# Two-layer RWKV kernel: layer norms with tokens on partitions, three products delivered by token, loops written out

## What was changed

Both layer norms work on tiles with 112 tokens on the partitions and two sequences of 512 channels on the free axis. VectorE takes statistics with bn_stats and bn_aggr, and works out two factors per token; ScalarE applies them; TensorE transposes the result into ps_x (eight transposes per norm), from where ScalarE's affine step writes the channel layout. The matmuls with the 1/512 matrix and ScalarE's squares are gone. The output, receptance and value products take the activations as the stationary operand and the weights as the moving one, 512 columns at a time, and leave tokens on partitions, so that residual, gating and store have that layout too; x_in, x_mid and out are laid out by token. Two small tiles are aliased elsewhere (tdt now lies in v_x, ostd in osum), kk gets a tile of its own, the pieces of each engine stand in a new order, and the hardware loops are written out as plain Python loops.

```diff
-        sq_a = xm[1]
+        xx = xm[1]
...
+        tdt = v_x[0:DD, 0:N]
...
-            def norm_sums(ps, src):
-                for c in range(CH):
-                    mm = nc.tensor.matmul(ps[:, 0:N], mean_w, cols(src, c), start=(c == 0), stop=(c == CH - 1))
-                return mm
...
+            def product_by_token(w, src, signal, free):
+                for b in range(NB):
+                    free(b)
+                    for c in range(CH):
+                        mm = nc.tensor.matmul(ps_x[0:T, b, 0:E], seq_cols(src, c, b), w[:, c, :],
+                                              start=(c == 0), stop=(c == CH - 1))
+                    mm.then_inc(signal, 1)
+            def turn(src, signal, free):
+                for h in range(2):
+                    free(h)
+                    for c in range(2 * h, 2 * h + 2):
+                        for b in range(NB):
+                            mm = nc.tensor.transpose(chunk(ps_x, c)[:, b * T:(b + 1) * T],
+                                                     src[0:T, b * E + c * P:b * E + (c + 1) * P], ident[0:T, 0:T])
+                    mm.then_inc(signal, 1)
+            def a_turn_mm(s):
+                pe.wait_ge(a_normed, nth(2, s, 2))
+                turn(x_a, a_turned, lambda h: after(pe, (s - 1, rec_ready, 2, h + 1)))
+            def c_turn_mm(s):
+                pe.wait_ge(c_normed, nth(2, s, 2))
+                turn(xn_c, c_turned, lambda h: after(pe, (s + 2, gate_ready, 2, h + 1), (s, wo_kept, 2, h + 1)))
...
+                free = lambda h: after(pe, (s - 3, xc_ready, 2, h + 1), (s - 1, gate_ready, 2, h + 1), (s, xa_ready, 2, h + 1))
+                free(0)
...
-                product(wo, o_ch, wo_done, lambda h: after(pe, (s + 2, rec_ready, 2, h + 1), (s - 1, fv_kept, 2, h + 1)))
-            def c_mean_mm(s):
-                pe.wait_ge(x1_ready, nth(1, s, 1))
-                after(pe, (s + 3, a_std, 1, 1), (s + 2, mix_read, MIX, MIX), (s - 1, c_std, 1, 1))
-                norm_sums(ps_m[:, 1, :], x1).then_inc(c_mean, 1)
-            def c_var_mm(s):
-                pe.wait_ge(c_squared, nth(1, s, 1))
-                after(pe, (s + 3, mix_read, MIX, 1))
-                norm_sums(ps_m[:, 1, :], xk).then_inc(c_var, 1)
+                product_by_token(wo, o_ch, wo_done, lambda h: after(pe, (s + 3, xa_ready, 2, h + 1), (s + 2, rec_ready, 2, h + 1), (s - 1, fv_kept, 2, h + 1)))
...
-                do(a_mean_mm, s + 2)
                 do(receptance_mm, s + 1)
+                do(a_turn_mm, s + 2)
                 do(sum_mm, s, 3)
-                do(a_var_mm, s + 2)
                 do(wo_mm, s - 1)
+                do(lora_mm, s + 2)
                 do(sum_mm, s, 4)
                 do(bonus_mm, s)
+                do(mix_mm, s + 2, 0)
                 do(gate_mm, s + 1)
                 do(sum_mm, s, 5)
-                do(c_mean_mm, s - 1)
-                do(lora_mm, s + 2)
-                do(mix_mm, s + 2, 0)
-                do(c_var_mm, s - 1)
-                do(sum_mm, s, 6)
+                do(c_turn_mm, s - 1)
                 do(mix_mm, s + 2, 1)
                 do(decay_mm, s + 2)
+                do(sum_mm, s, 6)
                 do(mix_mm, s + 2, 2)
                 do(sum_mm, s, 7)
...
-            with pe.Fori(0, LOOP_PAIRS) as k:
-                for n in range(2):
-                    slot(Step(k, 2, LOOP_FROM + n))
+            for s in range(FIRST_SLOT, LAST_SLOT + 1):
...
-            def a_centre(s):
-                dve.wait_ge(a_mean, nth(1, s, 1))
-                earlier(dve, s, 1, xa_ready, 1, 1)
-                after(dve, (s - 4, fv_done, 2, 2))
-                tt(by_row(xn_a), by_row(x_a), over_chunks(ps_m[:, 0, 0:N]), ALU.subtract).then_inc(a_centred, 1)
-            def a_reciprocal(s):
-                dve.wait_ge(a_std, nth(1, s, 1))
-                nc.vector.reciprocal(std_a[:, :], std_a[:, :]).then_inc(a_rstd, 1)
-            def a_norm(s):
...
+            def statistics(s, src, stat, mv, stats, var):
+                for b in range(NB):
+                    nc.vector.bn_stats(stat[0:T, b, :], tokens(src, b)).then_inc(stats, 1)
+                for b in range(NB):
+                    dve.wait_ge(stats, nth(2, s, b + 1))
+                    nc.vector.bn_aggr(mv[0:T, b, :], stat[0:T, b, :]).then_inc(var, 1)
+            def factors(s, std, mv, sd, rs, nm, rstd, scaled):
+                dve.wait_ge(std, nth(1, s, 1))
+                nc.vector.reciprocal(rs[0:T, :, 0], sd[0:T, :, 0]).then_inc(rstd, 1)
+                dve.wait_ge(rstd, nth(1, s, 1))
+                stt(out=nm[0:T, :, 0], in0=mv[0:T, :, 0], scalar=-1.0, in1=rs[0:T, :, 0], op0=ALU.mult, op1=ALU.mult).then_inc(scaled, 1)
+            def a_statistics(s):
+                dve.wait_ge(x_loaded, nth(16, s, 16))
+                statistics(s, x_a, stat_a, mv_a, a_stats, a_var)
+            def a_factors(s):
+                factors(s, a_std, mv_a, sd_a, rs_a, nm_a, a_rstd, a_scaled)
+            def c_statistics(s):
+                dve.wait_ge(x1_ready, nth(1, s, 1))
+                statistics(s, x1, stat_c, mv_c, c_stats, c_var)
+            def c_factors(s):
+                factors(s, c_std, mv_c, sd_c, rs_c, nm_c, c_rstd, c_scaled)
...
+                tt(tokens(x1), tokens(x1), tokens(xn_c), ALU.add).then_inc(x1_ready, 1)
...
+                do(a_statistics, s + 2)
                 do(read, s, 2)
                 do(scan, s, 3)
...
+                do(a_factors, s + 2)
                 do(read, s, 5)
...
-                do(a_centre, s + 2)
                 do(bonus_value, s)
                 do(read, s, 7)
                 do(scan, s, 8)
...
+                do(a_shift, s + 2)
                 do(read, s, 9)
                 do(scan, s, 10)
-                do(a_norm, s + 2)
+                do(lora_in_add, s + 2)
                 do(read, s, 10)
                 do(scan, s, 11)
+                do(c_residual, s - 1)
+                do(c_statistics, s - 1)
                 do(read, s, 11)
                 do(scan, s, 12)
-                do(a_shift, s + 2)
-                do(c_residual, s - 1)
+                do(mix_mul, s + 2, 0)
                 do(read, s, 12)
                 do(scan, s, 13)
-                do(lora_in_add, s + 2)
-                do(c_centre, s - 1)
+                do(mix_add, s + 2, 0)
+                do(c_factors, s - 1)
                 do(read, s, 13)
                 do(scan, s, 14)
+                do(mix_mul, s + 2, 1)
                 do(read, s, 14)
...
-                do(c_reciprocal, s - 1)
-                do(c_norm, s - 1)
-                do(mix_mul, s + 2, 1)
+                do(mix_add, s + 2, 1)
...
-            def a_square(s):
-                act.wait_ge(a_centred, nth(1, s, 1))
-                earlier(act, s, 1, r_done, 2, 2)
-                act_on(sq_a[:, :], xn_a[:, :], ACT.Square).then_inc(a_squared, 1)
             def a_deviation(s):
-                act.wait_ge(a_var, nth(1, s, 1))
-                act_on(std_a[:, :], ps_m[:, 1, 0:N], ACT.Sqrt, bias=eps[:, 0:1]).then_inc(a_std, 1)
+                act.wait_ge(a_var, nth(2, s, 2))
+                act_on(sd_a[0:T, :, 0], mv_a[0:T, :, 1], ACT.Sqrt, bias=eps[0:T, 0:1]).then_inc(a_std, 1)
+            def a_normalise(s):
+                act.wait_ge(a_scaled, nth(1, s, 1))
+                for b in range(NB):
+                    act_on(tokens(x_a, b), tokens(x_a, b), ACT.Identity, scale=rs_a[0:T, b, 0:1], bias=nm_a[0:T, b, 0:1]).then_inc(a_normed, 1)
             def a_affine(s):
-                act.wait_ge(a_normed, nth(1, s, 1))
                 act.wait_ge(pa_in, 16 * (layer(s) + 1))
                 act.wait_ge(att_loaded, nth(16, s, 16))
                 earlier(act, s, 1, xm_ready, MIX, MIX)
                 act_on(xa[:, :, 0], att_st[:, :], ACT.Copy)
...
+                for h in range(2):
+                    act.wait_ge(a_turned, nth(2, s, h + 1))
+                    for c in range(2 * h, 2 * h + 2):
+                        ins = act_on(now(xa, c), by_seq(chunk(ps_x, c)), ACT.Identity, scale=pa[:, LN1_W, c:c + 1],
...
+            def keep_tokens(s, done, dst, f, signal, **kw):
+                for b in range(NB):
+                    act.wait_ge(done, nth(2, s, b + 1))
+                    act_on(tokens(dst, b), ps_x[0:T, b, 0:E], f, **kw).then_inc(signal, 1)
             def wo_keep(s):
-                earlier(act, s, 1, fr_done, 2, 2)
-                keep(s, wo_done, lambda h: part(xr, h), ACT.Copy, wo_kept)
-            def c_square(s):
-                act.wait_ge(c_centred, nth(1, s, 1))
-                earlier(act, s, 1, gated, 1, 1)
-                act_on(xk[:, :], xn_c[:, :], ACT.Square).then_inc(c_squared, 1)
...
+                do(key_parts, s - 2)
                 do(spread, s, 0)
-                do(c_affine, s - 2)
-                do(key_parts, s - 2)
                 do(decay_out, s + 1)
+                do(key_keep, s + 1)
                 do(receptance_parts, s - 2)
```

(103 more changed lines are left out.)

104 lines of the change are left out of this document (44 added, 60 removed).

## What the kernel has to compute

```python
xa = ln(x, ln1_w, ln1_b)
sx = concat([state[:, 1:2] - xa[:, :1], xa[:, :-1] - xa[:, 1:]], axis=1)
xxx = tanh((xa + sx * maa_x) @ maa_w1).reshape(b, l, 5, 32)
xxx = einsum('blfd,fde->blfe', xxx, maa_w2)
xk, xw, xv, xr, xg = xa + sx * (maa_stack + xxx)          # five mixes
w = exp(-exp(time_decay + tanh(xw @ td_w1) @ td_w2))
r, k, v, g = xr @ Wr.T, xk @ Wk.T, xv @ Wv.T, silu(xg @ Wg.T)
for t in tokens:                                          # per head, state s is 16 x 16
    a = k_t[:, None] * v_t[None, :]
    out_t = r_t @ (u * a + s)
    s = a + w_t[:, None] * s
x1 = x + ((groupnorm(out) * gn_w + gn_b) * g) @ Wo.T
xc = ln(x1, ln2_w, ln2_b)
sx2 = concat([state[:, 0:1] - xc[:, :1], xc[:, :-1] - xc[:, 1:]], axis=1)
rr = sigmoid((xc + sx2 * ffn_maa_r) @ Wfr.T)
kk = square(relu((xc + sx2 * ffn_maa_k) @ Wfk.T))
return x1 + rr * (kk @ Wfv.T)
```

## The kernel as it stood

| | before |
|---|---|
| time, median of 3 runs | 1568.61 us (1566.66 to 1568.82) |
| the profiled execution | 1572.91 us, its span 1571.1 us |
| granted TensorE clock, mean | 0.958 |
| TensorE busy | 1339.8 us (85%) |
| VectorE busy | 1343.0 us (85%) |
| ScalarE busy | 634.0 us (40%), 94 table loads among it |
| GpSimd busy | 580.1 us (37%) |
| chain that ended last | PE 40%, DVE 36%, issue 15%, ACT 6% |

### One profiled run, no edit

One profiled execution on the slowest core, in us unless ns is written; L12 is line 12 of the kernel. 1 busy time (PEld: TensorE's weight loads), 2 busy tenths in 40 slices (PEclk: granted clock), 3 DMA queues, 4 the chain that ended last, 5 costly groups with the idle time before them and its releaser, 6 DMA issues.

```text
span 1571.1 us, 22951 instructions
## 1 busy us (share of the span) xinstructions
PE 1339.8 (85%) x8384; PEld 1166.0 (74%) x8384; DVE 1343.0 (85%) x1027; ACT 634.0 (40%) x1182; POOL 580.1 (37%) x516
## 2 busy tenths in 40 slices
PE   4887878989898997989899897989889898976576
PEld 3865667968697886969788786968779696965375
DVE  2269799999989999899989999898989999998921
ACT  2312235353354544344453535335353533534233
POOL 0035343343344343343434334343433343454300
PEclk9998989999999999999999999999999999998788
DMA  7235463636546364765536383553636354464210
GB/s 305 78 101 152 106 171 81 174 108 156 141 118 166 101 172 116 234 182 145 159 102 203 79 254 103 134 159 99 176 82 166 107 143 141 118 171 134 85 47 12
DMA packets 257431, 215.28 MB, mean 137 GB/s; under 512 B 107184, under 2 KB 240432, under 8 KB 255024
## 3 DMA queue, kind: packets, MB, share of 16 engines
q1 hardware_dynamic: 205104, 191.81, 42.8%
q10 hardware_dynamic: 52224, 22.02, 5.5%
HBM read 177.05 MB, written 36.70 MB: 136 GB/s over the span
## 4 chain that ended last, share of the span: by engine, by line
PE 40%; DVE 36%; issue 15%; ACT 6%; ACTq 1%; DMA 1%; DVEq 0%; SPq 0%
PE ps_x L496 22%; DVE ring L730 15%; DVE ring L737 8%; PE ps_m L529 5%; PE ps_m L514 5%; PE ps_m L487 3%; DVE xm L717 3%; PE ps_w L579 2%; PE ps_x L538 2%; DVE std_a L688 1%; DVE xm L702 1%; PE ps_x L545 1%; ACT L904 1%; DVE x L790 1%; ACTq L989 1%
## 5 line engine op out<-in xcount | busy, mean ns | idle before, releaser
L477 POOL TENSOR_TENSOR ring<-key,v_rep 128x888 f32<-128x888 f32 x256 | 531.2, 2075 | 30.1 <-DMA v_rep<-v_chan 29.8
L730 DVE TENSOR_TENSOR_SCAN ring<-ps_d,ring 128x896 f32<-128x896 f32 x256 | 514.9, 2011 | 20.9 <-ACT ps_d L904 20.9
L475 POOL COPY ring<-s 128x8 f32<-128x8 f32 x256 | 60.9, 238 | 870.9 <-DVE ring L737 823.3
L737 DVE TENSOR_TENSOR ring<-ring,rec 128x896 f32<-128x896 f32 x256 | 285.0, 1113 | 1.4
L579 PE MATMUL ps_w<-ring,con 128*32 128x224 f32 x2048 | 127.4, 368 | 42.2 <-DVE ring L737 42.2
L904 ACT ACT_TABLE_LOAD x94 | 120.6, 1283 | 89.6 <-PE ps_x L496 46.8
L529 PE MATMUL ps_m<-lor,lora 128*128 128x224 f32 x640 | 139.1, 360 | 12.7 <-ACT lor L904 10.1
L529 PEld LDWEIGHTS ps_m<-lor,lora 128*128 128x128 f32 x640 | 117.2, 190 | 29.5 <-ACT lor L904 16.6
L717 DVE TENSOR_TENSOR xm<-ps_m,sx 128x896 f32<-128x896 f32 x80 | 85.8, 1073 | 56.3 <-PE ps_m L529 56.3
L496 PE MATMUL ps_x<-xk,w_fk 128*128 128x224 f32 x512 | 106.8, 370 | 26.7 <-DVE xk L807 25.7
L496 PEld LDWEIGHTS ps_x<-xk,w_fk 128*128 128x128 f32 x512 | 101.0, 200 | 33.0 <-DVE xk L807 30.5
(11 more groups left out here) (82 smaller groups left out, 2040.5 us busy)
## 6 DMA issues: line engine op xcount, KB each, us to landing
v_rep<-v_chan SPq DMA_DIRECT2D x1024, 112.0 KB, 2.7
v_chan<-v_x ACTq DMA_DIRECT2D x16, 448.0 KB, 3.3
v_head<-v_x ACTq DMA_DIRECT2D x32, 224.0 KB, 5.1
v_bh<-v_head SPq DMA_DIRECT2D x16, 448.0 KB, 4.1
g_mid<-gate ACTq DMA_DIRECT2D x16, 448.0 KB, 3.0
gate<-g_mid SPq DMA_DIRECT2D x16, 448.0 KB, 3.7
o_head<-o_bh SPq DMA_DIRECT2D x16, 448.0 KB, 2.6
o_ch<-o_head SPq DMA_DIRECT2D x16, 448.0 KB
```

Source lines behind the costliest of these rows:

```text
L475: nc.gpsimd.tensor_copy(tile_of(i)[:, :, :, 0], s0[p][:, :, b, jp * PAIR:(jp + 1) * PAIR]).then_inc(kv_done, 1)
L477: nc.gpsimd.tensor_tensor(tile_of(i)[:, :, :, 1:T], over_pair(key[p], b, 0, T - 1), v_rep[:, n % VRING].rearrange("p q (j t) -> p q j t", ...
L730: nc.vector.tensor_tensor_scan(state, decay, state, 0.0, ALU.mult, ALU.add).then_inc(scanned, 1)
L737: tt(tile_of(i), tile_of(i), over_pair(rec[parity(s)], i // PER_SEQ, 0, T), ALU.mult).then_inc(read_done, 1)
```

## Measured

The kernel now needs 7.2% more time.

| | before | after |
|---|---|---|
| time, median | 1567.6 us (4 runs in this comparison) | 1680.1 us (1679.2 to 1681.9, 4 runs) |
| ratio | 1 | 1.0719, 95% interval 1.0701 to 1.0738 |
| span of the profiled execution | 1571.1 us | 1677.3 us |
| start of the first scan of VectorE | 96.5 us | 83.0 us |
| start of the last scan | 1482.2 us | 1594.1 us |

The change made the kernel 7.2% slower; the forecast was 2.4% faster. The two ends of the launch are 13.5 and 5.7 us shorter, as meant. The middle, 16 slots from the first to the last scan, grew from 1385.7 to 1511.1 us, by 125.4 us, or 7.8 us a slot: 125.4 - 13.5 - 5.7 = 106.2 us, the whole difference of the spans.

What follows compares the result with a forecast made beforehand. The prediction took TensorE and VectorE as almost equally loaded, TensorE becoming the tighter: 2 us a slot, 32 in all, plus some 6 at the ends, 1568.6 - 38, about 1531 us, range 1492 to 1568.

Steps and rivals of the forecast that it cites:

- TensorE and VectorE are almost equally loaded and take turns: Slot of about 87 us: 79 to 80 us TensorE work, 81 to 83 VectorE; gain on one alone soon capped.
- The saving of work on VectorE: Both norms lose centring, reciprocal and scaling, statistics passes are added: net about -3.8 us a step, 60 us over 16.
- a pass over 512 elements: VectorE's four added statistics passes, estimated at 512/896 of a pass, 0.61 us each.
- the tiny operations of both norms: Small operations added on VectorE, about 1 us a step.
- the widening from 896 to 1024 elements: Four VectorE passes cover more elements than before, adding some 0.5 us a step.
- The saving of work on TensorE: Norm sums go, products and transposes cost more: net -1.8 us a step, 29 us in all.
- the three products delivered by token: On TensorE, 8 matmuls of 512 columns take 8/7 of 6.4 us; three products add 2.7 us a step.
- the transposes: Sixteen on TensorE, 112 columns each, at half a matmul's 0.4 us, add 3.2 us a step.
- the norm sums: Four groups on TensorE of 31.8 us at most disappear, saving 7.7 us a step.
- The written-out loops: Written-out and looped slots are equally long in the profile, so writing out the loops was given no gain.
- The step that failed: Both engines' savings together yield about 2 us a slot, 32 in all, plus some 6 in first and last slots.
- The way to a slower time that was named: Transposes use ps_x: two more TensorE waits for ScalarE a slot, 2 us each; about 1600 us; slower's chance 0.12.

## Afterwards

### Why the prediction was wrong

The measured time is 1680.1 us where 1531 was forecast with a range of 1492 to 1568, and the change made the kernel slower instead of faster.

The main cause is the order in which the change lists the pieces of VectorE. It works out the factors of the second norm behind the first mix multiplication, a read-out, a scan and the mix addition. That is 5.3 us of work, and it cannot start before the product that stands last ahead of the second norm's transposes in TensorE's list, the gate product, has ended. The transposes wait for the factors by way of ScalarE, and everything behind them in TensorE's list waits too. TensorE stood idle 128 us in the launch there, 8 us in nearly each slot, and restarted at the lower clock. With the factors alone moved ahead of the multiplication, the idle time was 13 us and the kernel took 1569.5 us instead of 1680.1.

The second cause is the place of the gate product in TensorE's list, which the change moved behind the low-rank product and the first mix: with it ahead of them again, and the factors first, the kernel took 1498.2 us, because the gate product fills TensorE's wait for the low-rank product's input (53 us before the move, 7 after). With the gate product moved and the factors left where the change had them the kernel took 1617.5 us, and the idle time ahead of the transposes was unchanged: the multiplication then waited for its own mix product, which stands right ahead of the transposes as well. So neither order is a consequence of the other.

Point by point:

- That TensorE and VectorE are almost equally loaded and take turns was right, and it holds in the fast arrangement (factors first, gate product early): 77.9 and 78.0 us of work in a slot of 84.
- The saving of work on VectorE was forecast as 60 us and measured as 1343.0 - 1274.0 = 69. The terms that were named come to 57: a pass over 512 elements took 0.68 us, not the 0.61 estimated, and the tiny operations of both norms 1.25 us a step, not 1; the widening from 896 to 1024 elements affects three passes, not four, and costs 0.4 us a step. Most of the rest is passes that the change was not meant to touch and that ran shorter, the read-out multiplications (278.8 us instead of 285.0) and the token shift (18.0 instead of 22.5).
- The saving of work on TensorE was forecast as 29 us. Its terms were close: the three products delivered by token take 119.2 + 113.7 + 112.5 = 345.4 us instead of 304.9, 2.5 us more a step where 2.7 was forecast; the transposes take 46 us instead of the 124 of the norm sums, where 51 was forecast. That is -37 us. Measured, TensorE was busy 9.6 us longer, where products and mixes behind the idle times ran at the lower clock (the key product 129.6 us instead of 106.8, the mixes 153.8 instead of 139.1); in the arrangement that took 1498.2 us its busy time is 1303.4 us, 36 less than before.
- The written-out loops were given nothing, as written-out and looped slots looked equally long. Nearly right: the kernel before with only its loops written out took 1559.4 us, a ratio of 0.9935.
- The step that failed is the one that gave about 2 us a slot, 32 in all, and 6 at the ends. It took the saving of work of each engine for a saving of the slot, with the waits between the lists left as they were, though the change reorders all the lists. The ends gave 19 us, and each slot became 7.8 us longer. With both orders put right the slots give 46 us and the ends 26, what the written-out loops give (8 us) among it.
- The way to a slower time that was named was TensorE waiting for ScalarE to empty ps_x, at 2 us a round, a figure that no row of the kernel before gave (with the 6 us at the ends its terms add up to 1595 us, not 1600). It had the right place and direction and the wrong cause. With the gate product copied out of ps_x ahead of the second norm's scaling, TensorE still waited 101 us for the scaling, and the kernel took 1668.7 us, 11.5 less than the changed kernel. With the factors first the idle time ahead of these transposes was 13 us, with ps_x handed over as often as before. The wait that was named does show once the larger ones are gone: in the arrangement that took 1498.2 us TensorE waits 31 us there for the copy.

What was there to be read before the run: the new list of VectorE has the factors behind the first mix addition, and the multiplication ahead of that addition waits for the gate product (`earlier(dve, s, 1, g_done, 2, 2)`), which the new list of TensorE puts last ahead of the transposes. Adding up from the gate product's end what the slot after the change shows, 1.1 us for the multiplication, 1.0 for the read-out, 1.9 for the scan, 1.4 for the addition and 0.4 for the factors on VectorE, then 1.5 for the scaling, 1.3 for the table load and 0.6 for the first half of the copy on ScalarE, gives 9.2 us, of which TensorE covers 0.9 with sums: the 8.4 us of the trace, within rounding. All but the factors' and the scaling's durations could be had from the kernel before.

The Trainium skill says in "TensorE: Matmul & The Clock Gate", in its part on architectural detail, that the queues of ScalarE and VectorE are strictly first in, first out. By that rule a piece that waits holds up all behind it, ready or not, and the trace agrees: the factors' inputs were ready at 811.9 us, while VectorE stood idle 5.3 us ahead of the multiplication, until 819.8.

### What to carry to other kernels

Where each engine runs a fixed list, work saved on two engines may be worth nothing, as here, until the chain across the lists has been walked: for every piece that the other engine will wait for, look at which piece stands ahead of it in its list, and what that one waits for. When a change cuts the work and the time grows, look in the list of waits for the one that is new, and move the late producer ahead of the blocked piece before the idea is given up; here two moved lines, the factors in VectorE's list and the gate product in TensorE's, turned +7.2% into -4.6%. A product whose output is wanted late but whose input tile is to be overwritten soon belongs early, into a stretch in which its engine waits anyway: that was worth 71 us with the factors first and 63 without.

### What the runs showed of the hardware

- The idle time cost more than itself. Behind the idle 8.4 us of the slot shown, TensorE's granted clock was 0.50 from 829 to 832 us, the lower of its two levels, 1.2 GHz, and 1.00 again from 833 on: eight transposes took 1.73 us where they take 0.99 at full clock (in the kernel with the factors first), and the mix product behind them 2.86 where it takes 1.69, together 1.9 us in this slot. The key product of the feed-forward part, behind another 4 us of idle time, took 8.0 us, with a granted clock of 0.57 in its first 4 us, where a slot of the kernel before has 6.3. The Trainium skill's page "TensorE: Matmul & The Clock Gate" (Part 1) says that the throttled state is the default and that activity releases it; this trace agrees, 1.00 ahead of the idle time and 0.61 from 829 to 834 us, behind it.
- A product with the activations stationary and 512 columns moving took 7.1 us (113.7/16, the receptance product) for the same result as 16 matmuls of 224 columns in 6.4 us. The columns are 4096 to 3584, a ratio of 1.14; measured are 1.11 here and 1.13 and 1.16 for the value and the output product, so for these three shapes the count of columns was a fair estimate.
- The hardware loops, ten of the slots on three engines, cost 0.65% of this kernel (0.44 to 0.86%): 1567.8 us with them, 1559.4 without.
